# A graph-attention kernel: counting by signs, a merge laid out by columns, two waits and one product moved

### What does this kernel compute?

```python
q = (x @ q_w.T + q_b).reshape(n, HEADS, HEAD_DIM)      # k and v alike
scores = jnp.einsum('ehd,ehd->eh', q[row], k[col]) / jnp.sqrt(jnp.float32(HEAD_DIM))
scores = scores + edge_emb @ eb_w.T + eb_b
seg_max = jax.ops.segment_max(scores, row, num_segments=n)
exp_scores = jnp.exp(scores - seg_max[row])
seg_sum = jax.ops.segment_sum(exp_scores, row, num_segments=n)
attn = exp_scores / (seg_sum[row] + 1e-10)
out = jax.ops.segment_sum(attn[..., None] * v[col], row, num_segments=n).reshape(n, HIDDEN)
x = _layernorm(x + out @ out_w.T + out_b, axis=-1)
```

### What does the change do?

Counting goes in rounds of 13 steps. For six of them ScalarE writes the sign of (column + 0.5 minus digit) in one activation for each tile, instead of a square and a clipped line; TensorE sums these products apart, and one more product with a matrix of halves turns the sums of signs into counts. ScalarE's loop is written out. In ranking GpSimd waits in the middle of a group for TensorE's slots of two groups ahead instead of three. In attention the weighted values are computed before all eight additions into the accumulator instead of between the sixth and the seventh. The merge transposes the keys first and computes its flags on 128 partitions by 7 columns; ScalarE makes the resets; VectorE adds the halves of the accumulator in pieces between its own steps and adds the output bias at its end; GpSimd keeps an iota and the scatters, each of which waits for its own column only. The residual rows are no longer zeroed before they are loaded.

```diff
@@ prepare
-    R = 8
-    ours = [v for v in range(R) if v not in (1, 4, 6)]
-    theirs = [1, 4, 6]
+    R = 13
+    theirs = [1, 3, 5, 7, 9, 11]
+    ours = [v for v in range(R) if v not in theirs]
...
+            pe.wait_ge(zeroed, 9)
+            pe.wait_ge(up_kept, 1)
+            pe.matmul(step_ps[:, 0:BC], step_of[:], up_sum[:], start=True, stop=True).then_inc(stepped, 1)
...
-                for t in range(G):
-                    ins = act.activation(off2[:, i, t, :], c["iota_r"][:], ACT.Square,
-                                         bias=r["neg_lo"][:, ds((R * k + v) * G + t, 1)])
-                ins.then_inc(squared, 1)
...
-                act.activation(hot_of[:, i], off2[:, i], ACT.Relu, bias=1.0, scale=-1.0).then_inc(hot_of_ready, 1)
...
+                for t in range(G):
+                    at = (R * k + theirs[i]) * G + t
+                    ins = act.activation(up_to[:, i, t, :], iota_h[:], ACT.Sign, bias=r["neg_lo"][:, at:at + 1])
+                ins.then_inc(up_ready, 1)
...
-            dve.tensor_copy(cnt[:], cnt_ps[:, 0:BC])
+            dve.tensor_copy(up_sum[:], up_ps[:, 0:BC]).then_inc(up_kept, 1)
+            dve.wait_ge(counted, 2)
+            dve.tensor_copy(cnt[:], cnt_ps[:, 0:BC]).then_inc(up_kept, 1)
+            dve.wait_ge(stepped, 1)
+            dve.wait_ge(up_kept, 2)
+            dve.tensor_tensor(cnt[:], step_ps[:, 0:BC], cnt[:], ALU.add)
@@ rank
-                    if t == G // 2 and not until(k, v, 4) and inside(k, v, 3):
-                        pool.wait_ge(slots_ready, s + 3)
+                    if t == G // 2 and not until(k, v, 4) and inside(k, v, 2):
+                        pool.wait_ge(slots_ready, s + 2)
@@ attend
-                for t in range(6):
-                    if adds:
-                        add(bucket, *ago4, t)
                 if inside(*ago2):
                     weigh(*ago2)
-                for t in range(6, G):
+                for t in range(G):
                     if adds:
                         add(bucket, *ago4, t)
@@ merge, GpSimd
-            pool.memset(x_rows[:], 0.0).then_inc(x_cleared, 1)
-            with pool.Fori(0, B // FB) as i:
-                half = lambda m: acc[:, m, ds(i * FB, FB), :]
-                pool.tensor_tensor(half(0), half(0), half(1), ALU.add)
-
-            pool.wait_ge(x_in, 48)
-            with pool.Fori(0, B // FB) as i:
-                residual = x_rows[:, ds(i * FB, FB), :]
-                pool.tensor_tensor(residual, residual, bcast(c["b_rows"][:, 3 * D:], 1, FB), ALU.add)
-            pool.wait_ge(total_kept, MT)
...
             for j in range(MT):
+                pool.wait_ge(total_kept, j + 1)
@@ merge, VectorE
+            for i in range(3):
+                dve.tensor_tensor(half(0, i), half(0, i), half(1, i), ALU.add)
+            dve.wait_ge(ends_in, 16)
...
+            dve.tensor_tensor(breaks[:, 0, :], first, ends[:, AT - 1:AT + T - 1, 3], ALU.not_equal).then_inc(broken, 1)
+            dve.tensor_tensor(breaks[:, 1, :], last, first, ALU.not_equal).then_inc(broken, 1)
+            dve.wait_ge(cleared, 2)
+            dve.tensor_tensor(goes_row[:], ends[0:1, AT:AT + TP, 2], ends[0:1, AT - 1:AT + TP - 1, 2], ALU.is_equal).then_inc(broken, 1)
+            dve.wait_ge(act_done, 3)
+            dve.tensor_tensor_scan(run_max[:], reset[:, 0:2 * T], top[:], -BIG, ALU.add, ALU.max).then_inc(top_ready, 1)
...
+            dve.tensor_tensor(carry[:], here, end_b, ALU.is_equal)
+            dve.tensor_tensor(flag[:, 0], here, end, ALU.is_equal)
...
+            for i in range(3, 6):
+                dve.tensor_tensor(half(0, i), half(0, i), half(1, i), ALU.add)
...
+            for i in range(6, 9):
+                dve.tensor_tensor(half(0, i), half(0, i), half(1, i), ALU.add)
             for j in range(MT):
+                dve.wait_ge(total_ready, j // 3 + 1)
                 dve.tensor_copy(total[:, j, :], total_ps[:, j // 3, (j % 3) * MW:(j % 3 + 1) * MW]).then_inc(total_kept, 1)
+            dve.tensor_tensor(half(0, S - 1), half(0, S - 1), half(1, S - 1), ALU.add)
+            dve.wait_ge(x_in, 80)
+            for i in range(S):
+                residual = x_rows[:, i * FB:(i + 1) * FB, :]
+                dve.tensor_tensor(residual, residual, bcast(c["b_rows"][:, 3 * D:], 1, FB), ALU.add)
```

More of the change, by code:

```diff
@@ L377, in _ @@
                                zero[:]).then_inc(zeros_out, 16)
+            pool.memset(step_of[:], 0.0).then_inc(zeroed, 1)
+            for i, (at, value) in enumerate(((0, 0.5), (1, -0.5), (1 - P, 0.5))):
+                pool.wait_ge(zeroed, i + 6)
+                pool.affine_select(out=step_of[:], in_=step_of[:], compare_op=ALU.not_equal, fill=value,
+                                   base=at, pattern=[[-1, P]], channel_multiplier=1).then_inc(zeroed, 1)
             pool.wait_ge(blanks_out, 16 * G)
@@ L396, in _, with step @@
             pe.wait_ge(zeroed, 1)
-            pe.matmul(cnt_ps[:, 0:BC], zerob[:], zerob[:, 0:BC], start=True, stop=False)
+            for o in (cnt_ps, up_ps):
+                pe.matmul(o[:, 0:BC], zerob[:], zerob[:, 0:BC], start=True, stop=False)
             in_rounds(pe, step, SI // R, R)
-            pe.matmul(cnt_ps[:, 0:BC], zerob[:], zerob[:, 0:BC], start=False, stop=True).then_inc(counted, 1)
+            for o in (up_ps, cnt_ps):
+                pe.matmul(o[:, 0:BC], zerob[:], zerob[:, 0:BC], start=False, stop=True).then_inc(counted, 1)
+            pe.wait_ge(zeroed, 9)
+            pe.wait_ge(up_kept, 1)
+            pe.matmul(step_ps[:, 0:BC], step_of[:], up_sum[:], start=True, stop=True).then_inc(stepped, 1)
         @block.scalar
         def _(act):
[L403 to L407, removed]
+            def step(k, i):
+                if k > 0:
+                    act.wait_ge(hot_used, R * (k - 1) + theirs[i] + 1)
                 for t in range(G):
-                    ins = act.activation(off2[:, i, t, :], c["iota_r"][:], ACT.Square,
-                                         bias=r["neg_lo"][:, ds((R * k + v) * G + t, 1)])
-                ins.then_inc(squared, 1)
[L413 to L416, removed]
-                act.activation(hot_of[:, i], off2[:, i], ACT.Relu, bias=1.0, scale=-1.0).then_inc(hot_of_ready, 1)
[L419 to L424, removed]
+                    at = (R * k + theirs[i]) * G + t
+                    ins = act.activation(up_to[:, i, t, :], iota_h[:], ACT.Sign, bias=r["neg_lo"][:, at:at + 1])
+                ins.then_inc(up_ready, 1)
             act.wait_ge(lo_turned, 1)
@@ L428, in _ @@
             act.copy(lo_cols[0:left, full, :], lo_ps[0:left, full, :]).then_inc(lo_kept, 1)
-            in_rounds(act, step, SI // R, len(theirs))
+            act.wait_ge(half_ready, 1)
+            for k in range(SI // R):
+                for i in range(len(theirs)):
+                    step(k, i)
         @block.vector
@@ L1400, in merge @@
     TP = MT * P
+    AT = 2
+    NONE = -9.0
     with ExitStack() as ctx:
         sb, psum, sem = allocators(nc, ctx, "merge")
-        ends = sb("ends", [H, T, 4], F32)
+        ends = sb("ends", [H, AT + TP + 2, 4], F32)
         top = sb("top", [H, 2 * T], F32)
+        breaks = sb("breaks", [H, 2, T], F32)
         reset = sb("reset", [H, 2 * T + 1], F32)
         run_max = sb("run_max", [H, 2 * T], F32)
[L1407 to L1416, removed]
+        seg_max = sb("seg_max", [H, 2 * (TP + 1)], F32)
+        goes_row = sb("goes_row", [1, TP], F32)
+        cols = sb("cols", [P, 6 * MT + 2 * MT * H], F32)
+        spare = sb("spare", [P, MT], F32)
+        flag = sb("flag", [P, 6, MT], F32)
+        carry = sb("carry", [P, MT], F32)
+        begins = sb("begins", [P, MT], F32)
+        place = sb("place", [P, MT], F32)
+        scale = sb("scale", [P, 2, MT, H], F32)
         index = sb("index", [P, MT], I32)
@@ L1428, in merge @@
         goes_on_ps = total_ps.rearrange("p a b -> p (a b)")
[L1429 to L1433, removed]
+        top_ps = rest_ps
+        ends_in, piece_in, x_in, cleared, spare_ready, broken, act_done, top_ready = map(
+            sem, ("ends_in", "piece_in", "x_in", "cleared", "spare_ready", "broken", "act_done", "top_ready"))
+        spread, cols_turned, top_turned, rel_ready, exp_ready = map(
+            sem, ("spread", "cols_turned", "top_turned", "rel_ready", "exp_ready"))
+        flagged, part_ready, parts_turned, runs_ready, total_ready, total_kept, scattered = map(
+            sem, ("flagged", "part_ready", "parts_turned", "runs_ready", "total_ready", "total_kept", "scattered"))
         block = ctx.enter_context(nc.Block())
@@ L1436, in merge @@
         rest = T - full * P
+        assert rest and 2 * MT * H + 6 * MT <= 512
+        KEYS = ((0, 2), (0, 3), (-1, 2), (-1, 3), (-2, 3), (1, 2))
+        by_tile = lambda m: cols[:, m * MT:(m + 1) * MT]
+        tops = cols[:, 6 * MT:].rearrange("p (m j h) -> p m j h", m=2, h=H)
         @block.sync
         def _(sp):
-            sp.dma_start(ends[:], ends_dram).then_inc(ends_in, 16)
```

(135 more changed lines are left out.)

50 lines of the change are left out of this document (20 added, 30 removed).

### Where does the old version spend its time?

One profiled execution on the slowest core, in us unless ns is written; L12 is line 12 of the kernel. 1 busy time (PEld: TensorE's weight loads), 2 busy tenths in 40 slices (PEclk: granted clock), 3 DMA queues, 4 the chain that ended last, 5 costly groups with the idle time before them and its releaser, 6 DMA issues. The chain is left out here.

```text
span 2618.2 us, 58442 instructions
## 1 busy us (share of the span) xinstructions
PE 1839.4 (70%) x14649; PEld 1488.9 (57%) x14650; DVE 1625.8 (62%) x4834; ACT 1620.6 (62%) x3682; POOL 1777.6 (68%) x1799
## 2 busy tenths in 40 slices
PE   4657776677776777766277788888877778887315
PEld 4645555555555555555156666676666567776214
DVE  6534455444544455444167787787887887887766
ACT  8976777766777667774156566566566565564204
POOL 2006777777777777777677777777777777776355
PEclk9998888888888888888567777766677777776655
DMA  4022333333332333321144444444444444447303
GB/s 189 0 67 86 98 93 99 87 88 96 93 100 87 87 94 95 100 87 42 47 108 108 109 110 107 109 109 109 108 109 109 110 109 109 109 109 91 69 17 97
DMA packets 161592, 245.56 MB, mean 94 GB/s; under 512 B 44655, under 2 KB 104989, under 8 KB 161275
## 3 DMA queue, kind: packets, MB, share of 16 engines
q0 software_dynamic: 70528, 133.75, 21.7%
q1 hardware_dynamic: 84502, 107.97, 14.1%
q10 hardware_dynamic: 6509, 3.20, 0.4%
HBM read 216.08 MB, written 28.70 MB: 93 GB/s over the span
## 5 line engine op out<-in xcount | busy, mean ns | idle before, releaser
L1078 POOL DMA_INDIRECT attend_kv<-kv_rows,attend_rec x880 | 864.7, 983 | 281.8 <-issue 267.7
L682 POOL DMA_INDIRECT sorted_records<-rank_record,rank_row x832 | 803.9, 966 | 313.5 <-issue 247.2
L1139 PE MATMUL attend_sum_ps<-attend_wv,attend_hot 128*128 128x136 f32 x1760 | 363.4, 386 | 80.6 <-ACT attend_piece L1245 50.8
L1107 PE MATMUL attend_q_ps<-q,attend_hot_t 128*128 x2640 | 352.4, 259 | 95.7 <-DVE attend_prod L1294 87.6
L1139 PEld LDWEIGHTS attend_sum_ps<-attend_wv,attend_hot 128*128 128x128 f32 x1760 | 337.6, 284 | 95.4 <-issue 95.2
L870 DVE TENSOR_TENSOR rank_before<-rank_same_ps,below 128x512 bf16<-128x512 f32 x208 | 134.0, 686 | 371.9 <-PE rank_same_ps L728 371.9
L1107 PEld LDWEIGHTS attend_q_ps<-q,attend_hot_t 128*128 128x128 bf16 x2640 | 258.4, 103 | 184.6 <-issue 119.1
L1294 DVE TENSOR_TENSOR attend_prod<-attend_q_ps,attend_kv 128x512 f32<-128x512 f32 x220 | 142.2, 688 | 237.7 <-DMA attend_kv<-kv_rows,attend_rec 237.7
L1222 ACT CAST attend_hot<-attend_hot_b 128x1024 f32<-128x1024 bf16 x110 | 221.8, 2016 | 94.9 <-DVE attend_hot_b L1351 77.8
L771 PE MATMUL rank_project_ps<-w_kvq,rank_x_t 128*128 128x256 f32 x100 | 61.1, 715 | 289.5 <-ACT rank_x_t L826 289.5
L800 ACT ACTIVATE rank_off<-iota_r,neg_lo 128x128 bf16<-128x128 bf16 x832 | 254.8, 394 | 13.9 <-DVE rank_record L947 13.8
(11 more groups left out here) (273 smaller groups left out, 4198.3 us busy)
## 6 DMA issues: line engine op xcount, KB each, us to landing
rank_edges<-in_edge_attr SPq DMA_DIRECT2D x103, 512.0 KB
rank_lo_rows<-lo_by_tile SPq DMA_DIRECT2D x104, 256.0 KB, 3.5
attend_kv<-kv_rows,attend_rec POOLq DMA_INDIRECT x880
sorted_records<-rank_record,rank_row POOLq DMA_INDIRECT x832, 2.1
sorted_records<-prepare_blank POOLq DMA_DIRECT2D x8, 888.0 KB, 11.1
attend_rec<-sorted_records SPq DMA_DIRECT2D x110, 64.0 KB
merge_rows<-prepare_zero POOLq DMA_DIRECT2D x2, 1800.0 KB, 23.4
kv_rows<-rank_kv_out SPq DMA_DIRECT2D x49, 64.0 KB
```

Source lines behind the costliest of these rows:

```text
L682: pool.indirect_dma_start(rec_dram[:, :], bass.IndirectOffsetOnAxis(ap=row[:, v, t:t + 1], axis=0), record[:, v, t, :], None).then_inc(sca ...
L1078: pool.indirect_dma_start(kv[:, v, t, :], None, kv_dram[:, :], bass.IndirectOffsetOnAxis(ap=rec[:, v, t, H + 2:H + 3], axis=0)).then_inc(k ...
L1107: mm = pe.matmul(q_ps[:, q, t, :], hot_t[:, u, 4 * q + t, :], q3[:, ds(bucket[4 * q + t], 1), part, :], start=(part == 0), stop=(part == 2))
L1139: mm = pe.matmul(sum_ps[:, bank, i * W:(i + 1) * W], hot[:, u, t, :], wv[:, v % 4, t, :], start=True, stop=True)
```

### How long did it take before?

| | before |
|---|---|
| median of 3 runs | 2620.26 us (2616.73 to 2625.68) |
| the profiled execution, its span | 2619.94 us, 2618.2 us |
| busy share PE, DVE, ACT, POOL | 70%, 62%, 62%, 68% |
| counting, 22 to 154 us | PE busy 95.7 us (59.3 + 36.4), DVE 82.0 us (44.8 + 37.2) |
| ranking, 600 to 1000 us: 314 indirect DMAs | POOL busy 302.2 us, PE 285.5, ACT 283.3, DVE 194.1, PE clock 0.83 |
| attention, 1800 to 2300 us: 390 indirect DMAs | POOL busy 381.3 us, PE 402.1, ACT 300.3, DVE 400.0, PE clock 0.74 |
| merge | 2458.9 to 2548.9 us |
| finish | 2549 to 2618 us |

### What happened to the run time?

Run time stayed within half a per cent, up by 0.41%.

The changed kernel takes 2633.3 us (median of 17 runs, 2620.9 to 2639.1) against 2621.0 us (18 runs): the ratio is 1.0041, with a 95% interval of 1.003 to 1.0052, so it is slower by 0.4%. The profiled execution has a span of 2638.0 us against 2618.2, 19.8 us more.

| stage | before | after | difference |
|---|---|---|---|
| counting, end | 154.9 us | 139.6 us | -15.3 |
| end of counting to first scatter of ranking | 39.3 | 40.2 | +0.9 |
| ranking, first to last scatter | 1078.4 | 1069.5 | -8.9 |
| last scatter to first load of attention | 10.65 | 10.62 | 0.0 |
| attention, first load to start of merge | 1175.6 | 1259.1 | +83.5 |

What follows compares the result with a forecast made beforehand. Stages follow one another, so gains count in full; ScalarE bounds counting, GpSimd's issuing ranking and attention. 2620 less 15 (counting) less 45 (merge) gives 2560 us, range 2545 to 2576.

Steps and rivals of the forecast that it cites:

- Counting: Counting stage, bound by ScalarE: 134 us becomes 116 us of signs plus about 2 us extra; 15 us gain expected.
- the fourth part: Attention, weighted product moved before the additions: bound by GpSimd's issuing, so no change expected, within 10 us.
- VectorE's products wait for the loads whatever stands behind them: Attention: the reason given why moving the weighted product changes nothing, within 10 us.
- The way out that I did name: Attention: moved product delays additions and TensorE's sums at a lowered clock, 0.55 us a group, 110 times; 2620 us.
- the 134 us for the old form: Counting before: ScalarE's 312 squares, 94.1 us, and 39 clipped lines, 39.7 us, taken together as the stage's time.
- Merge: Merge: first scatter about 31 us after the ends' arrival, near 2493 instead of 2537.99; 45 us gain expected.
- The bias additions fit beside seven scatters: End of merge: VectorE's ten bias additions of about 0.8 us each were to fit beside GpSimd's seven scatters.
- Ranking: Ranking, bound by GpSimd's issuing: looser wait took next to nothing in the steady part; no change, within 10 us.

### Why was the prediction wrong?

The forecast was 2560 us, 60 us faster, from four parts taken one by one; the kernel became 12 us slower. Counting gained what was forecast (15.3 us), the merge a little less (40.3 of 45 us), and ranking 8.9 us that weren't forecast. The main cause of the measured outcome is the fourth part, the weighted product moved in front of the additions in attention: moved alone in the kernel before it cost 91 us (2707.6 against 2616.7 us), and put back alone in the changed kernel it left 2552.0 us, 65 us faster than before. The forecast gave a slower kernel a chance of 0.02.

**The step that failed: "VectorE's products wait for the loads whatever stands behind them", so no change in attention.** It is true that attention is bound by GpSimd's issuing, 0.95 us for one indirect DMA and 0.30 us to the next. From that I concluded that VectorE's order doesn't matter while VectorE isn't the bound. But VectorE's order sets how long an issue takes. The product, 1.2 us with both inputs in SBUF, keeps an issue of GpSimd waiting, and the issue ends about 0.83 us after the product whenever it began. In the kernel before the product stood behind an addition that reads one input from PSUM, and issues that began 0.08 to 0.30 us ahead of it took 0.95 us; most of the issues that it held began 0.7 to 1.0 us behind its start and lost 0.1 to 0.4 us. In the changed kernel it stands directly behind a scan of 0.42 us that also reads both inputs from SBUF. An issue that begins in the scan isn't served between the two and waits through both: it takes up to 2.31 us. The row of scan and product, 1.53 us, is longer than the 1.25 us from issue to issue, so 84 of the 110 groups lose about 1.3 us: 83.5 us net, nearly all of it in the issues' busy time (947.2 instead of 864.7 us). With one addition put between scan and product the kernel took 2554.0 us. The Trainium skill, "SBUF — State Buffer", section "Who interferes with whom", says that a VectorE instruction with two SBUF inputs contends with a GpSimd instruction that reads SBUF, and that one of the two blocks fully; the traces agree, with 2.11 us for an issue that takes 0.95 alone.

**The way out that I did name was the wrong mechanism.** As the strongest case for the other side I gave delayed additions, and TensorE's sums behind them at a lowered clock, at 0.55 us a group. The size was near (0.76 us a group measured), the mechanism not. With one addition in front of the product and seven of eight still behind it, the kernel took 2554.0 us; with all eight in front of it, so that none waits for the product, it took 2651.6 us, as the product then lay on one issue of each group and put the next one under a comparison with both inputs in SBUF. TensorE's granted clock was 0.64 in attention (1300 to 2300 us) instead of 0.70 to 0.74, and with the product put back it was 0.73 between 1400 and 2300 us, as in the kernel before, and 0.64 with all additions first. So the low clock goes with the long groups, but it didn't make them long: GpSimd's idle time before its loads was 279.6 us instead of 281.8. Why the clock fell stays open.

**The evidence was on the table.** The forecast itself read from the trace that a comparison of 8 by 880 took 17.7 us beside GpSimd's additions, and said the two engines were in each other's way. It used that for the merge and not for attention, although the kernel before already had 102 issues that took 1.01 us or more under the product, most of them 1.09 us and some 1.32, among those of 0.95.

**Counting: the mechanism right, the sum right by errors that cancelled.** 15 us expected, 15.3 measured at the end of counting. ScalarE bounds it still, with no wait before a sign. But the 134 us for the old form added two busy times that overlap: from the first square to the end of the last clipped line it was 128.3 us. The 384 signs took 112.4 us instead of 116, and the extra product and sum at the end took 1.0 us; no table load shows in the trace. By these figures the gain is 128.3 less 112.4 less 1.0, or 14.9 us.

**Merge: the mechanism right, one term wrong.** 45 us expected, 40.3 measured. The first scatter was to start 31 us after the ends' arrival and started after 27.2; set against the start of the merge it came 48.0 us earlier than before. The two scans took 3.8 us each without GpSimd beside them, instead of the 5.0 that was taken from the kernel before, where GpSimd was adding the bias. The three comparisons that read every fourth element took 1.8 us each with GpSimd idle, not 1.06, so the 1.7 us that two of them took before hadn't been contention; the 17.7 us of the third had. "The bias additions fit beside seven scatters" failed for the same reason as attention: ten additions back to back, both inputs in SBUF, held the second scatter, which took 8.68 us, and gave 7.7 us back. With them left out the kernel was 6.4 us faster, and the scatters took 8.9 instead of 16.3 us.

**Ranking: forecast as no change, 8.9 us gained.** I looked at the steady part alone, where GpSimd waited 4.9 us in 400 for TensorE's slots. The wait costs at the start of the stage, before TensorE has a lead: 13.4 us before 300 us, and 3.6 with the looser wait. With the old wait put back alone, the kernel was 8.8 us slower (2560.8 against 2552.0 us).

### What carries over to other kernels?

When GpSimd issues indirect DMAs without a pause, it is the bound, and an instruction of VectorE with both tensor inputs in SBUF is a cost to it even if VectorE has time to spare: look in the timeline for issues longer than the usual one and for what VectorE ran under them. Two such instructions directly behind one another act as one: a row of 1.53 us, longer than the 1.25 us from issue to issue, caught an issue in 84 of 110 groups here. So keep the rows short, and put an instruction with an input in PSUM between them; one addition of 0.27 us took 75 us off this kernel. The place within the step counts as well, as the product behind all eight additions cost 99.6 us over its old place, so read the timeline and measure two or three places. A wait that costs nothing in the steady part of a loop can still cost at its ramp; read the first groups by themselves.

### What did the runs show of the hardware that I had not expected?

An indirect DMA's issue on GpSimd takes 0.95 us, and if a product, comparison or addition of VectorE with both inputs in SBUF holds it, it ends 0.81 to 0.87 us after that instruction or row of instructions ends: at 2003.76 and 2004.59, at 2008.08 and 2008.91, at 2018.87 and 2019.69, at 2010.16 and 2010.99, and at 2559.19 and 2560.06. Behind a scan alone it ends 0.76 us after the scan. So what waits lies about 0.1 to 0.2 us into the issue. This is an estimate: 0.95 less 0.83, and less 0.76.

An instruction that VectorE starts directly behind another one of that kind keeps the issue waiting that came during the first: no issue got in between scan and product, where issues that began 0.08 to 0.30 us ahead of the product took 2.10 to 2.31 us (168 of 169), against 0.94 to 0.96 us for 182 that began as far ahead of a product with an addition in front of it.

The waiting goes the other way too. An issue that began within 0.04 us of the scan's start took its 0.95 us, and the scan took up to 0.49 us instead of 0.42 (2017.05, with the issue at 2017.09, in the kernel with one addition first). The Trainium skill, "SBUF — State Buffer", section "SBUF: two separate sides", gives the ports to whichever instruction starts first, for all of that instruction; the traces agree on who goes first, and on the length for VectorE's instruction, but an issue of 0.95 us delayed the scan by only 0.08 us.

Ten additions back to back left no gap for GpSimd either: the issue waited through all of their 7.42 us. Additions with one input in PSUM, eight of 0.25 us in a row in the same groups, lengthened no issue (0.94 us at 2019.99 with seven such additions from 2018.79 on, in the kernel with one addition first). A comparison in bf16 held an issue as the product in f32 did (1.46 us).

The changed kernel's 17 runs spread over 18 us, and the 18 of the kernel before over 9 us. A number of groups that lose an issue which differs from run to run would do that; it was not tested.
